# Which engine makes the rounded copy of x in a masked-attention kernel

**Profile.** How to read it: one execution, slowest core, us unless ns; L and a number is a source line. 1 busy time by engine, 2 the same in 40 slices (tenths; PEclk the granted TensorE clock), 3 DMA queues, 4 the chain that set the end, 5 groups by cost and what they waited for, 6 DMA issues and landing times.

```text
span 739.6 us, 18705 instructions
## 1 busy us (share of the span) xinstructions
PE 698.5 (94%) x5396; PEld 666.7 (90%) x5396; DVE 624.4 (84%) x1717; ACT 529.3 (72%) x1017; POOL 448.0 (61%) x514
## 2 busy tenths in 40 slices
PE   3779999999999999999999999999999999999794
PEld 3679999999998999999998999989999999999794
DVE  3578898999979999798997989979997999998675
ACT  3577777777876786777866877777787678777664
POOL 1445558576574756648474674847657485676940
PEclk9999999999999999999999999999999999999997
DMA  2696657759495674758666594765848477574712
GB/s 71 225 241 176 186 172 205 211 161 256 146 246 166 187 228 148 222 174 229 193 181 193 156 261 145 230 181 160 252 146 247 163 192 224 155 231 136 186 40 87
DMA packets 149757, 137.00 MB, mean 185 GB/s; under 512 B 84160, under 2 KB 133312, under 8 KB 149696
## 3 DMA queue, kind: packets, MB, share of 16 engines
q1 hardware_dynamic: 147968, 136.35, 63.2%
q10 hardware_dynamic: 1728, 0.01, 0.1%
HBM read 100.67 MB, written 16.78 MB: 159 GB/s over the span
## 4 chain that ended last, share of the span: by engine, by line
PE 76%; DVE 12%; issue 7%; ACT 3%; POOL 1%; DVEq 1%; DMA 0%; ACTq 0%; POOLq 0%
PE ps_o L829 40%; PE ps_scores L809 24%; PE ps_sT L794 6%; DVE pT_lo L583 3%; PE ps_x L819 3%; PE ps_sT L795 3%; DVE probs L578 2%; DVE ax_lo L592 2%; DVE leaky L605 1%; DVE y L625 1%; ACT leaky L465 1%; DVE xT_lo L589 1%; ACT ax_hi L439 1%; ACT xT_hi L437 0%; ACT pT_hi L431 0%
## 5 line engine op out<-in xcount | busy, mean ns | idle before, releaser
L829 PE MATMUL ps_o<-x_hi,pT_hi 128*128 128x258 f32 x1024 | 299.4, 292 | 4.1 <-POOL x_lo L392 4.1
L829 PE MATMUL ps_o<-x_hi,pT_lo 128*128 128x258 f32 x1024 | 290.7, 284 | 0.0
L829 PE MATMUL ps_o<-x_lo,pT_hi 128*128 128x258 f32 x1024 | 289.8, 283 | 0.0
L384 POOL TENSOR_SCALAR bits<-adj_rows 128x1024 bf16<-128x1024 int32 x128 | 137.1, 1071 | 203.3 <-PE ps_sT L795 182.1
L465 ACT ACTIVATE leaky<-ps_scores,steep_c 128x256 f32<-128x256 f32 (+2 forms) x192 | 111.8, 583 | 178.1 <-PE ps_scores L809 178.0
L829 PEld LDWEIGHTS ps_o<-x_hi,pT_hi 128*128 128x128 f32 x1024 | 194.5, 190 | 5.6 <-POOL x_lo L392 4.3
L829 PEld LDWEIGHTS ps_o<-x_lo,pT_hi 128*128 128x128 f32 x1024 | 195.0, 190 | 0.6
L829 PEld LDWEIGHTS ps_o<-x_hi,pT_lo 128*128 128x128 f32 x1024 | 194.3, 190 | 0.0
L583 DVE TENSOR_TENSOR pT_lo<-probs,pT_hi 128x1024 fp32r<-128x1024 f32 x128 | 178.8, 1397 | 8.0 <-ACT pT_hi L431 6.4
L392 POOL TENSOR_TENSOR x_lo<-x_rows,x_hi 128x256 fp32r<-128x256 f32 x128 | 149.3, 1166 | 10.7
L809 PE MATMUL ps_scores<-xT_hi,ax_hi 128*128 128x384 f32 (+2 forms) x384 | 136.0, 354 | 15.2 <-DVE maxes L605 11.0
(11 more groups left out here) (71 smaller groups left out, 940.9 us busy)
## 6 DMA issues: line engine op xcount, KB each, us to landing
adj_rows<-in_adj_dram SPq DMA_DIRECT2D x128, 512.0 KB, 3.9
x_prep<-in_x_dram SPq DMA_DIRECT2D x64, 256.0 KB, 2.8
x_rows<-in_x_dram SPq DMA_DIRECT2D x64, 256.0 KB, 2.9
out_dram<-y SPq DMA_DIRECT2D x30, 512.0 KB, 3.6
maskT<-bits SPq DMA_TRANSPOSE x128, 2.7
out_dram<-y SPq DMA_DIRECT2D x1, 768.0 KB, 3.7
out_dram<-y SPq DMA_DIRECT2D x1, 256.0 KB, 3.3
a_cols<-in_L_gnn_a_rel_dram ACTq DMA_DIRECT2D x2, 2.5 KB, 3.6
```

Of the source, the lines that this page charges most:

```text
L384: pool.tensor_scalar(bits[:, j % BITS_SLOTS, :], adj_rows[:, j % ADJ_SLOTS, :], -1.0, MASKED, ALU.add, ALU.mult).then_inc(bits_ready, 1)
L829: last = pe.matmul(ps_o[:, q % 2, 0:DS], left[:, q % 2, a, :], right[:, half, a, :], start=(a == 0 and m == 0), stop=(a == TILES - 1 and m ...
```

**Timings so far.**

| what | value |
|---|---|
| median of 3 runs | 742.53 us (741.39 to 742.57) |
| the profiled execution | 741.45 us, its span 739.6 us |
| TensorE matmuls (PE) busy | 698.5 us, 94% |
| VectorE (DVE) busy | 624.4 us, 84% |
| ScalarE (ACT) busy | 529.3 us, 72% |
| GpSimd (POOL) busy | 448.0 us, 61% |
| mean granted TensorE clock | 0.99 of full speed |
| chain that ended last | PE 76%, DVE 12%, issue 7%, ACT 3%, POOL 1% |
| ScalarE idle, waiting for the scores of TensorE | 178.0 us, 171 times |
| GpSimd's x_hi copies (L390) | 128 of 624 ns on average, 79.9 us |
| GpSimd's x_lo differences (L392) | 128 of 1166 ns on average, 149.3 us |

**Task.**

```python
e_struct = jnp.einsum('bid,bjd,rd->bijr', hidden, hidden, a_rel)
tenc = jax.lax.stop_gradient(jnp.cos(A_interval[..., None] * time_w))
e_time = jnp.einsum('bijt,rt->bijr', tenc, t_rel)
e = jax.nn.leaky_relu(e_struct + e_time, negative_slope=LRELU_SLOPE)
idx = jnp.clip(adj - 1, 0, 4)[..., None]
sel = jnp.take_along_axis(e, idx, axis=-1)[..., 0]
alpha = jnp.where((adj >= 1) & (adj <= 5), sel, NEG)
alpha = jax.nn.softmax(alpha, axis=-1)
return jnp.einsum('bij,bjd->bid', alpha, hidden)
...
x = _layernorm(x + _L0_gnn_ref(x, adj, adj, L0_gnn_a_rel, L0_gnn_t_rel, L0_gnn_time_w), axis=-1)
```

**Modification.** The copy of x that rounds it to the hi part moves from GpSimd's tensor_scalar to an activation on ScalarE, which stands in ScalarE's step behind steep_scores and ahead of raise_pT, for the same tile (7 ahead). GpSimd keeps the difference, for which it waits on ScalarE's copy, and takes it behind the norm's applies of its step instead of ahead of them.

```diff
@@ GpSimd
             def split_x(g, loop):
                 half, c = g // TILES % 2, g % TILES
                 until_all(pool, loop, (x_rows_loaded[g % PAIR // 2], 16 * (g // PAIR + 1), 16),
                           (o_ready, (g // TILES - 1) * TILES, PAIR))
-                pool.tensor_scalar(x_hi[:, half, c, 0:D], x_rows[:, g % PAIR, :], 1.0, 1.0, ALU.mult, ALU.mult).then_inc(x_hi_ready, 1)
                 until(pool, x_hi_ready, g + 1, loop, PAIR)
                 pool.tensor_tensor(x_lo[:, half, c, 0:D], x_rows[:, g % PAIR, :], x_hi[:, half, c, 0:D].bitcast(F32),
                                    ALU.subtract).then_inc(x_lo_ready, 1)
...
             def step(q, loop):
                 if present(q + CONVERTED, loop):
                     convert(q + CONVERTED, loop)
-                if present(q + SPLIT, loop):
-                    split_x(q + SPLIT, loop)
                 for c in APPLIED[q % TILES]:
                     g = q - q % TILES - TILES + c
                     if present(g, loop):
                         apply_norm(g, loop)
+                if present(q + SPLIT, loop):
+                    split_x(q + SPLIT, loop)
@@ ScalarE
+            def raise_x(g, loop):
+                until(act, x_rows_loaded[g % PAIR // 2], 16 * (g // PAIR + 1), loop, 16)
+                until(act, o_ready, (g // TILES - 1) * TILES, loop, PAIR)
+                act.activation(x_hi[:, g // TILES % 2, g % TILES, 0:D], x_rows[:, g % PAIR, :], ACT.Copy).then_inc(x_hi_ready, 1)
...
                 if present(q - 1 + SCORES, loop):
                     steep_scores(q - 1 + SCORES, loop)
+                if present(q + SPLIT, loop):
+                    raise_x(q + SPLIT, loop)
                 if present(q, loop):
                     raise_pT(q, loop)
```

**After the run.** The kernel now needs 0.54% more time.

The changed kernel takes 746.32 us (median of 20 runs, 741.95 to 749.0) where the kernel before takes 741.45 us (20 runs, 740.2 to 743.35): ratio 1.0054, 95% interval 1.0043 to 1.0065. It is slower by 0.54%. The profiled execution took 746.61 us, its span is 744.7 us.

A forecast was written before the change was run, and what follows sets the result against it. TensorE, busy for 94% of the span, was taken to bound the kernel, so only its waits count. Sum: 742.5 - 4.1 (end) + 2 (middle) + 1 (start) = 741.4 us, range 737 to 746.5.

The forecast's parts named there:

- The middle: TensorE's wait for VectorE's leaky maxima in most batches: ScalarE's copy delays the leaky activation, up to 5 us, half counted: plus 2.
- The slower case: Copy shows fully at every batch's leaky wait (plus 5), first masks 4 us late, only 4.1 us return: 747.4 us.
- The end: Last batch's attend: without GpSimd's 4.6 us of copies the last difference comes in time, TensorE's whole wait goes: minus 4.1 us.
- The start: Path before the first attend: a few 0.3 us copies, and GpSimd's first adj conversions behind late copies: plus 1 us.

**Why the prediction was wrong.**

The forecast was 741.4 us (737 to 746.5), faster; the kernel takes 746.32 us and is slower by 0.54%. It was the sum of three terms and came to a change of -1.1 us (from 742.5 us, the median of the first three runs; that of 20 is 741.45); the measured change is +4.9 us. All three terms were too low.

**The cause of the outcome.** The change made VectorE 0.63 us later at the end of each pass of the 16-step loop: its last mask ended 0.86 us behind the begin of TensorE's attend, where it had been 0.23 us (this distance is what lateness means below). At that point VectorE stands for over 3 us before the first instruction of the next pass, and TensorE waits for it; every bit of this lateness is added to TensorE's stall. Five stalls grew from 6.84 to 10.07 us in sum, and behind two of them TensorE's granted clock fell to 0.50, which took 2.4 us more. Start-up took 1.7 us, and 1.85 us came back at the end. That is 3.2 + 2.4 + 1.7 - 1.85 = 5.4 us, against 5.1 us between the two spans.

**What made VectorE late.** Two things. ScalarE's copy (0.41 us) stands ahead of pT_hi and VectorE gets its operand 0.31 us later. And GpSimd, which now waits for the copy and takes the difference behind the applies, converts the next tile's masks right under VectorE's pT_lo, which took 1.93 us at each pass end where it had taken 1.38; the mask behind it was shorter in turn (1.09 for 1.32 us), net 0.32 us. With GpSimd's new timing kept and the copy left out, VectorE was late by 0.55 us, 0.32 more than before; with the copy added and GpSimd's work and order kept, by 0.38 us, 0.15 more; with the conversion held back until VectorE's mask was written, pT_lo took 1.23 us and the lateness fell to 0.15 us, with the copy still there. The page "SBUF — State Buffer" of the Trainium skill (section "Who interferes with whom") says that a VectorE instruction with two SBUF inputs contends with a GpSimd instruction that reads SBUF. The traces agree: in the changed kernel pT_lo takes 1.22 us with nothing of GpSimd beside it (15 cases) and 1.63 us on average where a conversion overlaps it (86 cases, 1.21 to 2.02).

In time the two parts are not of one size. With the copy added and GpSimd's work kept the kernel took 746.8 us, and with GpSimd's new timing and no copy 739.3 us; the kernel before, run beside both, took 741.95. So in these runs the copy costs 4.9 us and GpSimd's new timing alone gains 2.7. But most of what the copy alone cost at the pass ends is not its lateness (0.15 us five times): VectorE also stood longer there (3.56 us on average for 3.21), and the clock fell twice.

**The middle: said plus 2 us, measured plus 5.5.** Here the step failed, and not only its size. It said that TensorE waits "once in most batches" for VectorE's maxima because VectorE waits for ScalarE's leaky activation. Of the ten waits five are in the first 42 us, and the other five come once in 16 tiles, at the end of a loop pass. The activation that I read (256 columns, at 396.94 us) belongs to the next group of scores: the VectorE instruction that released TensorE handled 384 columns, whose activation had been done since 393.2 us. It was late because VectorE itself had stood for 3.27 us. The two instructions, before the change:

```profile
392.65 0.58 ACT L465 ACTIVATE leaky<-ps_scores,steep_c 128x384 f32<-128x384 f32 x1 [0.86 <-PE ps_scores L809]
397.52 0.56 DVE L605 CUSTOM_DVE_ANT_0 leaky<-ps_scores,leaky 128x384 f32<-128x384 f32 x1
```

The trace before showed this: an idle VectorE between its last and first instruction of a pass, put down to an attend that had long ended. It also said that the difference would fall beside PSUM reads and no longer beside pT_lo. That was right (the difference went from 1166 to 706 ns), but the conversion took its place, and pT_lo rose from 1397 to 1513 ns on average. The slower case that was given with the forecast, 747.4 us with 5 us for this wait, lies near the result by luck: it has a copy delaying the activation in some 14 batches, where the runs show lateness and the clock at five pass ends.

**The end: said minus 4.1 us, measured minus 1.85.** TensorE still waited 2.3 us for the last difference. The forecast took the 4.6 us of GpSimd's copies off and held that the applies' new place takes nothing back. But 17 us ahead of the stall GpSimd had waited 3.3 us for ScalarE's copy, and the work that it then did with hardly a pause, up to the last difference, took 19.3 us where it had taken 21.4. The copies' 4.6 us were gone, but the five differences took 5.1 us (before, four of them, 3.6) and the four conversions 6.1 (before 4.9). The eight applies took 8.2 us in both, so the step that failed is the one by which the rest of GpSimd's work would stay as it was.

**The start: said plus 1 us, measured plus 1.7.** Three copies stood in the chain up to the first attend, 0.41 us each. Some 0.7 us more is in TensorE's first 18 score products (5.03 us for 4.38): those of 384 columns took 0.52 us each until 19.4 us, where before they took 0.34 from 18.03 us on, and 0.52 us is what they take where the granted clock is 0.50 (before, at 45.97 us). With the same start-up instructions, the kernel whose DMA issue is held back at the pass end lost just 0.3 us, so part of the 1.7 us is chance.

**What decides between fast and slow here** is the length of VectorE's stand at the pass end, and the prediction did not know of it. The changed kernel with GpSimd's old order alone takes 735.9 us, 10 us less. Only 1.7 us of that is lateness (0.52 for 0.86 us); the stand fell from 3.2 us to between 1.75 and 2.16, as the output's store, and the loads queued behind it, now waited for the later applies and left the DMA engines empty (share 0.00 in the 1.5 us ahead of VectorE's last mask, 0.99 in the changed kernel). Two runs tell this apart from GpSimd's order itself. The changed kernel with nothing but its DMA issue held back in the last step of a pass takes 739.05 us, with a stand of 1.9 to 2.4 us at an unchanged lateness. And the 735.9 us kernel with its stores issued one step later, so that the loads go out in time again, takes 747.4 us, with a stand of 3.5 us at an unchanged lateness. That 739.05 us is less than the 741.62 us of before does not make the change a gain, as before had its DMA engines busy at the pass end. The kernel before with the same hold was not run. An estimate from the figures above: with its lateness of 0.23 us and that run's stand of 2.24, its stalls would be 0.4 us each, 2.0 in sum for 6.84, and its time some 736.8 us, still 2 us less than the changed kernel's.

What VectorE waits for in its stand is not recorded outright, but the traces have DMA packets marked as instruction, of 8 KB, at every one of the 40 pass ends of the eight kernels. In 38 of them VectorE came back 1.2 to 1.8 us after the end of the last such packet, in the other two (where one more packet ended only just ahead of VectorE's return or behind it) 1.55 and 1.64 us after the end of the one before. In the changed kernel that last packet ended 1.7 to 2.0 us behind VectorE's mask, and in the 735.9 us kernel, with the DMA engines empty, 0.3 to 0.5 us. The page "Runtime: NRT & Kernel Launch" of the Trainium skill (section "Instruction fetch mechanics") says that a taken branch to code outside what the sequencer holds forces a DMA fetch of that code before the engine goes on. That fits the traces: the stand is there at each taken branch, absent (-0.08 us) where straight code enters or leaves the loop, and mostly the longer the later those packets come. Which engine a packet was for is not recorded, nor what fills the 1.2 to 1.8 us behind it, so the fetch is the likely cause and not a shown one; that the DMA traffic sets the length of the stand is shown by the two runs. It was not tried how the kernel does with another loop length.

**What to carry to other kernels.**

In a software pipeline with a hardware loop, look at each engine's gap between the last instruction of a pass and the first of the next, before anything else: an engine with little lead turns it into a stall of all, and here every 0.3 us by which it came later there was paid in full, while between the pass ends the change cost nothing. Moving work off an engine also moves what it does next: ask what will now run at the same time as the two-input instructions of its neighbour, not only what has gone. And an order that holds the DMA queue back can be a gain by accident: compare two kernels at the same DMA share at the pass end before calling one order better, and where it pays make such a pause there on purpose.

**What the runs showed of the hardware.**

- VectorE stands for 1.75 to 4.02 us at the taken branch of its loop, in 40 of 40 cases; 1.75 to 2.37 us in the ten with the DMA engines empty or nearly so ahead of it, 2.28 to 4.02 us in the thirty others. DMA packets marked as instruction (8 KB) lie at each of them, and VectorE comes back 1.2 to 1.8 us after one has ended.
- TensorE's stall was VectorE's lateness (end of its last mask behind the begin of TensorE's attend) plus that stand, minus 2.05 to 2.08 us, in all 40, over stalls from 0.21 to 2.33 us. The pipeline is that exact, so one constant read in one kernel held for seven others.
- Of the stalls at pass ends, none of 1.75 us or less was followed by the lower clock level; of the thirteen from 1.91 to 2.33 us, seven were, at a price of 1.1 to 1.2 us each. The 20 runs of the changed kernel lie 7 us apart, the slower ones mostly at a lower mean clock (0.983 to 0.996); four runs of the one without such stalls (735.9 us) lie 0.6 us apart.
- pT_lo (128x1024, two SBUF inputs) takes 1.22 us alone and 1.63 us on average, up to 2.02, where a conversion of int32 masks on GpSimd overlaps it; 1.32 us beside the norm's applies (27 cases of the changed kernel).
